# Context blocks of attention: transposed by a DMA and stored in one piece, in place of VectorE squares and four stores

### Which function is being tuned?

```python
x = transpose(query, (1, 0, 2)).reshape(sq * b, h)      # query: 4 x 4096 x 2048, f32
mixed = x @ Wqkv.T                                      # 16 heads of 128
attn = softmax(einsum('gqd,gkd->gqk', q, k) / sqrt(128), axis=-1)
ctx = einsum('gqk,gkd->gqd', attn, v)                   # the blocks that the change handles
x = layernorm(query + (ctx @ Wproj.T + bproj))
w_gu, w_down = dequant_fp4(...)                         # 4-bit weights, per-group scales
gate, up = split(x @ w_gu.T)
y = (silu(gate) * up) @ w_down.T                        # 5632 wide
out = layernorm(x + y / sqrt(mean(y * y) + eps))
```

### Which lines change?

VectorE's transpose goes, with its waits. `ctxg` becomes two buffers, the second in the kilobyte behind the first. SyncE waits for `ctx_evac`, issues one transposing DMA from `ctxg` to `ctxt`, waits until it has landed, and stores `ctxt` with one DMA. VectorE waits before it writes a `ctxg` buffer until the transposing DMA two blocks back has landed.

```diff
 def ctx_stores(c, j):
-    return 64 * ((c - j) // TURNED_RING + 1)
+    return 16 * ((c - j) // TURNED_RING + 1)
...
-        self.ctxg = at(r5 + 6144, "ctxg", [128, 4, 128], BF16)
+        self.ctxg = [at(r5 + 6144 + 1024 * j, f"ctxg{j}", [128, 4, 128], BF16) for j in range(2)]
...
     v.wait_ge(S.rcp_done, c + 1)
-    if c >= 1:
-        v.wait_ge(S.ctx_turned, c)
-    v.tensor_tensor(out=M.ctxg[:].rearrange("p (b t) d -> p b t d", b=2),
+    if c >= 2:
+        v.wait_ge(S.ctx_turned, 16 * (c - 1))
+    v.tensor_tensor(out=M.ctxg[c % 2][:].rearrange("p (b t) d -> p b t d", b=2),
...
-    if c >= TURNED_RING:
-        v.wait_ge(S.ctx_stored[c % TURNED_RING], 64 * (c // TURNED_RING))
-    v.wait_ge(S.ctx_evac, c + 1)
-    v.transpose(out=M.ctxt[c % TURNED_RING][:], in_=M.ctxg[:].rearrange("p q d -> p (q d)")
-                ).then_inc(S.ctx_turned, 1)
...
 def sp_ctx_store(y, S, M, c):
     s, l, qc, _ = step_of(16 * c)
     n2 = head_column(s, l)
-    y.wait_ge(S.ctx_turned, c + 1)
-    out = M.d_ctxT[n2, 4 * qc:4 * qc + 4].rearrange("q (b i) (a j) -> a i (q b) j", b=4, a=4)
-    for a in range(4):
-        y.dma_start(out=out[a], in_=M.ctxt[c % TURNED_RING][32 * a:32 * (a + 1), :].rearrange(
-            "i (k j) -> i k j", j=32)).then_inc(S.ctx_stored[c % TURNED_RING], 16)
+    turned = M.ctxt[c % TURNED_RING][:].rearrange("d (q t) -> d q t", q=4)
+    y.wait_ge(S.ctx_evac, c + 1)
+    if c >= TURNED_RING:
+        y.wait_ge(S.ctx_stored[c % TURNED_RING], 16 * (c // TURNED_RING))
+    y.dma_start_transpose(out=turned, in_=M.ctxg[c % 2][:].rearrange("p q d -> p (q d)")
+                          ).then_inc(S.ctx_turned, 16)
+    y.wait_ge(S.ctx_turned, 16 * (c + 1))
+    y.dma_start(out=M.d_ctxT[n2, 4 * qc:4 * qc + 4].rearrange("q d t -> d q t"),
+                in_=turned).then_inc(S.ctx_stored[c % TURNED_RING], 16)
```

### Where does the old version spend its time?

One profiled execution on the slowest core, in us unless ns is written; L12 is line 12 of the kernel. 1 busy time (PEld: TensorE's weight loads), 2 busy tenths in 40 slices (PEclk: granted clock), 3 DMA queues, 4 the chain that ended last, 5 costly groups with the idle time before them and its releaser, 6 DMA issues.

```text
span 3799.5 us, 82731 instructions; the slowest of 8 cores (3792.7 to 3799.5 us)
## 1 busy us (share of the span) xinstructions
PE 3726.2 (98%) x30982; PEld 2431.4 (64%) x31393; DVE 2419.2 (64%) x4358; ACT 1434.4 (38%) x1738; POOL 222.0 (6%) x421
## 2 busy tenths in 40 slices
PE   7999999999999999999999999999999999999998
PEld 5888888887888888888754444444444444444443
DVE  3466666666776666767336778876604687666328
ACT  0255655556555555566862222112110111221001
POOL 1100000000000000000000000000001010000002
PEclk9999999999999999999999999999999999999999
DMA  9868767686776767777755567732357433222576
GB/s 137 133 125 149 135 137 153 125 159 127 160 148 132 150 130 137 156 143 157 143 127 172 193 213 259 261 122 106 105 164 233 147 129 133 89 89 95 152 212 213
DMA packets 380571, 574.86 MB, mean 151 GB/s; under 512 B 186000, under 2 KB 264848, under 8 KB 360592
## 3 DMA queue, kind: packets, MB, share of 16 engines
q1 hardware_dynamic: 330496, 364.45, 31.5%
q0 software_dynamic: 46080, 183.52, 28.3%
q10 hardware_dynamic: 3600, 21.50, 1.4%
HBM read 584.06 MB, written 138.41 MB: 190 GB/s over the span
## 4 chain that ended last, share of the span: by engine, by line
PE 92%; DVE 2%; ACT 2%; DMA 2%; issue 2%; POOL 0%; DVEq 0%; ACTq 0%; POOLq 0%; SPq 0%
PE pJ L642 14%; PE pS L790 14%; PE pC L735 11%; PE pS L716 10%; PE pJ L652 10%; PE pC L790 8%; PE pS L878 6%; PE pJ L790 6%; PE pJ L758 6%; PE pC L878 3%; PE pJ L878 3%; ACT P L985 2%; DMA x<-xc 1%; PE pS L783 0%; DMA wraw_scr<-bits 0%
## 5 line engine op out<-in xcount | busy, mean ns | idle before, releaser
L985 ACT ACTIVATE P<-pS 128x1024 bf16<-128x1024 f32 x1024 | 1036.9, 1026 | 485.1 <-PE pS L716 474.8
L735 PE MATMUL pC<-V,P 128*128 128x129 bf16 x8192 | 633.1, 220 | 2.1 <-DVE ctxg L1264 1.7
L716 PE MATMUL pS<-Q,K 128*128 128x512 bf16 x1711 | 536.4, 379 | 19.9 <-ACT P L985 1.6
L735 PEld LDWEIGHTS pC<-V,P 128*128 128x128 bf16 x8192 | 534.0, 98 | 34.1 <-issue 5.0
L642 PE MATMUL pJ<-x,wq 128*128 128x256 bf16 x2256 | 326.6, 273 | 5.9 <-DMA x<-xc 2.7
L642 PEld LDWEIGHTS pJ<-x,wq 128*128 128x128 bf16 x2256 | 212.8, 98 | 80.5 <-issue 8.2
L1045 ACT ACTIVATE slo<-tu 128x512 bf16<-128x512 f32 x88 | 55.4, 630 | 477.4 <-DVE tu L1455 477.4
L1833 POOL DMA_DIRECT2D x<-xc x260 | 138.6, 535 | 1654.2 <-PE pJ L652 1596.3
L652 PEld LDWEIGHTS pJ<-wq,x 128*128 128x128 bf16 x3024 | 196.4, 98 | 45.5
L642 PE MATMUL pJ<-xs,ws 128*128 128x256 bf16 x1504 | 222.1, 273 | 3.4 <-DVE xs L1149 1.7
L652 PE MATMUL pJ<-wq,x 128*128 128x128 bf16 x3024 | 224.0, 219 | 0.1
(11 more groups left out here) (213 smaller groups left out, 5508.9 us busy)
## 6 DMA issues: line engine op xcount, KB each, us to landing
x<-xc POOLq DMA_DIRECT2D x264, 512.0 KB, 7.3
wraw<-wraw_scr SPq DMA_DIRECT2D x88, 1024.0 KB, 4.8
wraw_scr<-bits SPq DMA_DIRECT2D x88, 512.0 KB, 5.3
wd<-wdt_scr SPq DMA_DIRECT2D x75, 512.0 KB, 5.0
wd<-wdn_scr SPq DMA_DIRECT2D x60, 512.0 KB, 4.2
wdn_scr<-bits SPq DMA_DIRECT2D x44, 512.0 KB, 5.3
wt<-wdn_scr SPq DMA_DIRECT2D x44, 512.0 KB, 7.4
wdt_scr<-wt SPq DMA_DIRECT2D x44, 512.0 KB, 8.9
```

The source lines that it names most:

```text
L716: mm = t.matmul(M.pS[n % 2][:, h * 512:(h + 1) * 512], M.K[s % 2][:, l, kt * 128:(kt + 1) * 128], M.Q[s % 2][:, l, qc * 512:(qc + 1) * 512 ...
L735: mm = t.matmul(M.pC[:, o:o + 129], M.P[n % 3][:, h * 512 + qt * 128:h * 512 + (qt + 1) * 128], M.V[s % 2][:, 2 * p + h, l, :], start=(p = ...
L985: a.activation(out=M.P[n % 3][:], in_=M.pS[n % 2][:], func=AF.Exp, bias=0.0, scale=NORM).then_inc(S.exp_done, 1)
```

### How fast was the old version?

| | before |
|---|---|
| measured runs, us | 3799.86, 3802.87, 3934.19 (median 3802.87) |
| profiled execution, us | 3801.07 |
| its span, slowest core, us | 3799.5 (cores 3792.7 to 3799.5) |
| TensorE matmul busy | 3726.2 us, 98% |
| VectorE busy | 2419.2 us, 64% |
| ScalarE busy | 1434.4 us, 38% |
| share of the chain that ended last | PE 92%, DVE 2%, ACT 2%, DMA 2%, issue 2% |
| granted TensorE clock | 0.996 to 0.998 of full on all cores |
| DMA packets, all / under 512 B | 380,571 / 186,000 |

### Faster or slower?

Run time stayed within half a per cent, up by 0.17%.

The changed kernel took 3809.78 us in the median of 20 runs, the kernel before 3802.89 us in the median of 20. The ratio is 1.0017, with an interval of 1.001 to 1.0024: slower by 4 to 9 us. The forecast was 3801 us and no change.

What follows compares the result with a forecast made beforehand. The prediction took TensorE to bound the kernel. From 3802 us it took 2 us gained from VectorE and added 2 us for a later store at the end of attention: no change, 3801 us, range 3788 to 3822 us.

Steps and rivals of the forecast that it cites:

- TensorE bounds the kernel: Whole kernel: TensorE's matmuls are busy for 3726.2 of 3799.5 us, and no stage of attention leaves it idle for long.
- VectorE's 45 us of transposes lie off its path: Attention: 64 transposes of 711 ns leave VectorE, idle a third of the time; at most about 8 us could come back.
- the 2 us to be gained from VectorE: TensorE's waits for VectorE: of at most about 8 us that removing the transposes could give back, 2 were expected.
- the 2 us for a later store at the end of attention: End of attention: a slightly later context store matters only there, costing 2 us or so.
- a transpose that lands within about 7 us delays nothing: SyncE's queue after a context block: the next weight store was issued 6.6 us after the first store, so SyncE's wait costs nothing.
- the transposing DMA would add nothing: DMA engines: many 64-byte store pieces go, a transposing DMA of unknown duration comes; no cost entered the sum.
- the other side of the bet: Attention: slow transposing DMA delays weight stores and x loads; TensorE loses 2 us in 56 blocks, 3913 us; chance 0.08 (over 2% slower).

### Why was the prediction wrong?

Two parts of the predicted mechanism held: TensorE bounds the kernel, and VectorE's 45 us of transposes lie off its path. TensorE was busy for 3729 us of 3808 us after the change, and leaving VectorE's transposes out of the old kernel, with nothing added, gave 3800.7 us where the old one gave 3803.3 us: a gain of 2 or 3 us in the medians, with an interval that also holds no gain. The time of 3809.8 us lies inside the range of 3788 to 3822 us, which is wide enough to hold a loss that the working had put at nothing; "no change" failed: the kernel is slower by a ratio of 1.0017, interval 1.001 to 1.0024, which is about 7 us (by the medians 5 us, 3807.6 against 3802.9 us). Of the two small terms, the 2 us to be gained from VectorE were about right; the 2 us for a later store at the end of attention had no row behind them, and none were lost there: from the last context block to the end the cores took 1844.2 us on average before and 1844.3 us after.

The step that failed is "a transpose that lands within about 7 us delays nothing", by which SyncE's new wait was put at no cost. The 6.6 us of slack were read between the stores and the next weight store after one ordinary block, near 1425 us, where SyncE had been waiting for VectorE anyway. There they held: in the new kernel a transpose issued at 1418.96 us had landed by 1424.62 us, and the weight store followed at 1426.32 us, when its unit was ready. They don't hold from 945 to 1010 us. There VectorE unpacks weights back to back, to make up for a pause, and each unit waits for the weight store of two units before. In the old kernel SyncE issued that store 0.5 us after the unit was ready. In the new one SyncE, in order, stood until the transposed block had landed. That took only 3 us, yet the store went out 1.6 us after the unit was ready, into the traffic of the x loads; it took about 11 us to land instead of 6. VectorE stood for 7.9 us in front of the projection result that TensorE needed.

**The main cause of the loss is this wait of SyncE in front of the weight stores.** In the profiled executions, one of each kernel, TensorE's waits for that projection result rose from 1.8 to 7.0 us a core. With the wait and the store moved behind the block's weight stores, and nothing else changed, they were back at 1.6 and 1.8 us in two executions, and so was the time at which the 56th of the 64 context blocks was reached, as far as that edit reaches: on average over the cores 1820.5 and 1820.2 us, where the old kernel had 1820.4 us and the new one 1826.4 us. The whole time followed only in part: 3804.5 us, a ratio to the old kernel of 1.0009 with an interval of 0.9999 to 1.0019. With a wait for its four stores added to the old kernel, which has no transposing DMA, they rose to 4.1 us, and its runs had a median of 3808.4 us against 3803.3 us (the interval of that ratio, 0.9967 to 1.0028, doesn't exclude no change). On the slowest core of the new kernel the two stalls were 8.8 us, against one of 2.4 us on the same core before, and the granted TensorE clock fell with each: 0.94 over 30 us and 0.86 over 25 us, where it had been 1.00. The core whose longest such stall was 1.6 us kept its clock and ended at 3792.3 us. Core by core, the two profiled executions differ by anything from 5 us gained to 12.5 us lost, and the slowest of eight cores sets the time.

The second step that missed is that the transposing DMA would add nothing. The prediction had no row for its duration, counted the small packets that went, and named a slow transpose only as the other side of the bet. The hardware queue's share of the DMA engines did not go down (31.4% to 32.3% on the cores before, 31.6% to 32.1% after): with every transpose issued twice, each further one took about 1.6 us of all 16 engines, an estimate from the share, and at times far longer. With SyncE's wait out of its way, the changed kernel took 3804.5 us; with a plain copy of the same size in place of the transposing DMA, 3799.4 us. The 5.1 us between them came with waits of TensorE in which the profile shows nothing that it waited for, 3.1 us a core against 0.1 us; with every transpose issued twice they were 6.4 us, and the time 3822.4 us. The longest, 9.6 us, lay over a packet of instructions that took 12 us instead of about 1 us. The Trainium skill, "Runtime: NRT & Kernel Launch", section "Instruction fetch mechanics", says that fetching is hidden behind the pace of issue in straight-line code. That agrees with the old kernel, whose cores show 0.2 us of such waits at most, and not with these runs, where the instruction packets stood among the slow packets of a transpose and of other loads.

In the profiled execution of the changed kernel these waits are only 0.2 us a core, so the loss seen in that one comes through the wait that hangs on the transpose. But the changed kernel is not safe from them: with the wait moved, about half of them (13.4 of 24.9 us over the eight cores, the 9.6 us among them) fell into the last slot, where nothing had been moved. That the profiled execution of the changed kernel shows none there may be luck, and how much they add to its median is not known; the changed kernel with a plain copy in place of the transpose and the wait left where it is would have told and was not run. It is not shown either why packets take so long at such moments, nor which part of the stall near 990 us is the 1.6 us of later issue and which the slower landing, since the wait moves both. The rival that the mere shift of VectorE's work makes the loss fell: leaving VectorE's transposes out of the old kernel made it no slower.

The other side, as the prediction told it, was this very chain: weight stores come late, VectorE stands in its order before projection results, and TensorE waits. It blamed the load on the DMA engines and not SyncE's wait, and its price was mis-sized: 2 us in each of 56 blocks gave 3913 us, while the stalls came at two spots.

### What carries over to other kernels?

An engine that only issues DMAs, in order, is a shared resource: before a wait for a landing is put into its program, look at what stands behind it, in the stretch where that is needed most and not in an average one. Here moving the wait behind the weight stores took away those stalls, though the waits that come with the transposing DMA itself were left. Count DMA load by the time that the packets hold the engines, not by their number: a third fewer small packets and a transposing DMA came out even, and in its slowest moments instruction packets came late too. And with eight cores the slowest sets the time, so a stall that comes on some cores only is still paid in full.

### What did the runs show of the hardware?

- A transposing DMA of 128x512 bf16 took 1.6 us of all 16 DMA engines on average, estimated from the share of the hardware queue with twice as many of them. With two of them in flight beside other loads, the packets of that queue added up to 100% of 16 engines for 15 us and moved 0.33 MB. It landed after 6.0 us in the median of the changed kernel's slowest core, 22.5 us at most, and after 5.7 to 6.4 us in the medians of all cores; a plain copy of the same block landed after 4.0 to 4.7 us.
- The DMA view lists instruction packets (q8) beside the data queues, and they can be slow with them: one of 16 KB took 12 us instead of about 1 us while a transposing DMA was in flight and 47 GB/s were moved, and TensorE stood for 9.6 us. In the profiled kernels without a transposing DMA such waits came to 0.1 us a core at most.
- Stalls of 4.4 us of TensorE came with windows of 30 and 25 us at a granted clock of 0.94 and 0.86 of full, one of 3.3 us (kernel before, core 4) with a window of 30 us at 0.89; with one of 2.4 us (kernel before, core 0), and on the core of the changed kernel with none over 1.6 us in that stretch, it stayed at 1.00.
